# Filling the experts' pipeline: where the attention's products and additions stand among its first slots

## What was changed

On TensorE two more products stand ahead of the slots, and each slot's products come behind the slot's own instructions and are those of chunks two further on. GpSimd's weights come behind the slot as well and two further on. VectorE adds two chunks ahead of a slot and the rest of the slot's chunks inside it, behind the normalisation's sums. The aggregation of the statistics of pairs 1 to 3 moves from slot -3 to slot -2, directly ahead of their variance. The variance's matmul of the first pair is issued between products 9 and 10, as before.

```diff
-def steps(eng, ahead, step, between=None):
+def steps(eng, ahead, step, between=None, behind=None):
     for s in range(-ahead, SIDES):
-        if between and s <= 0:
+        if between:
             between(s)
         step(*divmod(s, SIDES))
+        if behind:
+            behind(s)
...
-            for i in range(APPLY_FIRST + 2):
+            for i in range(APPLY_FIRST + 4):
                 apply.weights(pool, i)
 
-            def between(s):
-                for i in apply_at(s, 2):
+            def behind(s):
+                for i in apply_at(s, 4):
                     apply.weights(pool, i)
-            steps(pool, 8, step, between)
+            steps(pool, 8, step, behind=behind)
...
-            for i in range(APPLY_FIRST):
+            for i in range(APPLY_FIRST + 2):
                 if i == PER + 1:
                     first.mean_mm(pe)
+                elif i == PER + 2:
+                    first.variance_mm(pe)
                 apply.product(pe, i)
-            first.variance_mm(pe)
 
             def between(s):
-                for i in apply_at(s):
-                    apply.product(pe, i)
                 if s == -2:
                     rest_of.mean_mm(pe)
                 elif s == -1:
                     rest_of.variance_mm(pe)
-            steps(pe, 8, step, between)
+
+            def behind(s):
+                for i in apply_at(s, 2):
+                    apply.product(pe, i)
+            steps(pe, 8, step, between, behind)
...
+            def attend(chunks):
+                for i in chunks:
+                    apply.add(dve, i)
+                    apply.stats(dve, i)
+
...
                 if live(i):
                     norm.sums(dve, i, two)
+                if isinstance(i, int):
+                    attend(apply_at(SIDES * k + u)[2:])
                 weigh(k, u, 1, 4)
...
             def between(s):
-                for i in apply_at(s):
-                    apply.add(dve, i)
-                    apply.stats(dve, i)
-                if s == -3:
+                attend(apply_at(s)[:2])
+                if s == -2:
                     rest_of.aggregate(dve, apply)
-                elif s == -2:
                     rest_of.variance(dve)
                 elif s == -1:
                     rest_of.factors(dve)
```

## The computation

```python
# layer 0, attention, on the normalised x; softmax over the tokens
xs = xs + Q @ KV                      # the product and the addition that are moved
x_gn = group_norm(xs, gn_weight, gn_bias)      # statistics over a whole image and group
x = x + x_gn
# layer 0, experts, on tokens t of x
n = layernorm(t)
top_p, top_i = top_k(softmax(n @ router_w + router_b), 2)
t = t + sum_k top_p[k] * (n @ expert_w[top_i[k]] + expert_b[top_i[k]])
```

## The kernel as it stood

| | |
|---|---|
| median of three runs | 809.17 us |
| the profiled execution's own time | 810.02 us |
| its span in the trace | 808.2 us |
| granted TensorE clock, mean | 0.942 |
| TensorE matmul busy | 695.3 us (86%) |
| VectorE busy | 647.4 us (80%) |
| ScalarE busy | 472.6 us (58%) |
| GpSimd busy | 449.7 us (56%) |

### Its profile

One profiled execution on the slowest core, in us unless ns is written; L12 is line 12 of the kernel. 1 busy time (PEld: TensorE's weight loads), 2 busy tenths in 40 slices (PEclk: granted clock), 3 DMA queues, 4 the chain that ended last, 5 costly groups with the idle time before them and its releaser, 6 DMA issues. The chain is left out here.

```text
span 808.2 us, 17264 instructions
## 1 busy us (share of the span) xinstructions
PE 695.3 (86%) x4149; PEld 402.8 (50%) x4176; DVE 647.4 (80%) x1898; ACT 472.6 (58%) x1040; POOL 449.7 (56%) x903
## 2 busy tenths in 40 slices
PE   5999997587699999999999886999995999977980
PEld 3666664223544444444344224777773455536860
DVE  4999997699687887878878755777754999978987
ACT  2666664037677777777775222666660465556980
POOL 3555553434477776777767643655540666650570
PEclk9999998599699999999999996999995999998995
DMA  5222210003444544544444202222200544420019
GB/s 178 76 65 77 66 53 1 27 1 115 127 125 129 129 108 130 129 130 122 112 130 104 53 1 91 80 78 78 78 15 25 186 181 179 162 101 1 1 45 372
DMA packets 40672, 78.00 MB, mean 97 GB/s; under 512 B 5424, under 2 KB 5552, under 8 KB 40496
## 3 DMA queue, kind: packets, MB, share of 16 engines
q1 hardware_dynamic: 40624, 77.46, 30.5%
HBM read 18.71 MB, written 16.78 MB: 44 GB/s over the span
## 5 line engine op out<-in xcount | busy, mean ns | idle before, releaser
L312 POOL TENSOR_TENSOR YA<-YA 128x512 f32<-128x512 f32 x96 | 100.1, 1042 | 106.2 <-DVE YA L299 76.6
L1057 DVE TENSOR_TENSOR YA<-PS,YA 128x512 f32<-128x512 f32 x192 | 125.4, 683 | 23.0 <-PE PS L962 16.1
L266 DVE BATCH_NORM_STATS2 YA<-PS 128x6 f32<-128x64 f32 x768 | 109.3, 214 | 35.2 <-PE PS L258 33.8
L982 PE MATMUL PS<-YA 128*64 128x512 f32 x512 | 123.8, 605 | 0.0
L905 ACT ACTIVATE YA<-YA,small 64x256 f32 (+1 forms) x128 | 107.6, 841 | 4.6 <-DVE small L717 1.3
L844 POOL TENSOR_TENSOR YA<-YA 128x512 f32<-128x512 f32 x64 | 81.5, 1277 | 41.2 <-ACT YA L895 41.2
L303 ACT ACTIVATE YA<-YA,W 128x8 f32<-128x8 f32 x96 | 28.5, 297 | 83.3 <-POOL YA L286 83.3
L258 PE MATMUL PS<-W,YA 128*128 128x128 f32 x384 | 62.5, 289 | 16.7 <-DMA YA<-x_dram 7.7
L258 PEld LDWEIGHTS PS<-W,YA 128*128 128x128 f32 x384 | 48.8, 149 | 53.7 <-issue 42.5
L962 PE MATMUL PS<-YA 128*128 128x512 bf16 x171 | 62.6, 388 | 8.5 <-DVE YA L1057 2.9
L895 ACT COPY YA<-PS 128x512 f32<-128x512 f32 x64 | 37.6, 588 | 54.6 <-PE PS L982 52.2
(11 more groups left out here) (191 smaller groups left out, 1561.2 us busy)
## 6 DMA issues: line engine op xcount, KB each, us to landing
YA<-x_dram SPq DMA_DIRECT2D x64, 256.0 KB, 2.8
X<-YA SPq DMA_DIRECT2D x64, 256.0 KB, 2.3
YA<-YA SPq DMA_DIRECT2D x128, 128.0 KB, 2.4
YA<-X SPq DMA_DIRECT2D x32, 256.0 KB, 2.3
x_scratch<-YA SPq DMA_DIRECT2D x32, 256.0 KB, 2.2
out_dram<-X SPq DMA_DIRECT2D x16, 512.0 KB, 4.9
W<-wpk_dram SPq DMA_DIRECT2D x1, 1032.0 KB, 6.9
YA<-mpk_dram SPq DMA_DIRECT2D x1, 778.0 KB, 5.9
```

The source lines that it names most:

```text
L266: ins = nc.vector.bn_stats(side.st[par][:, 6 * g:6 * (g + 1)], side.tok[par][:, g * C:(g + 1) * C])
L312: nc.gpsimd.tensor_tensor(views(side.xT[four]), views(side.xT[four]), groups(side.rstd[par]), ALU.mult).then_inc(s.norm, 1)
L982: mm = nc.tensor.matmul(moP[h * C:(h + 1) * C, :], mw("WE")[:, e * C:(e + 1) * C], xg[2 * e + h], start=False, stop=(e == E // 2 - 1), ski ...
L1057: nc.vector.tensor_tensor(xg[q], gbD[q % 2][:, :], dup[four][q % 2], ALU.mult).then_inc(s.xgd, 1)
```

## Timing with the edit

About level: a run takes 0.39% less time than it did.

The changed kernel takes 805.94 us, the median of seven runs (805.13 to 806.58), against 809.17 us before (seven runs, 807.78 to 810.63). The ratio is 0.9961, with a 95% interval from 0.995 to 0.9971: 3.2 us faster.

The account below looks back on a forecast made before the run. VectorE was taken to bound the kernel where the change acts. Terms of 1.2 us (wait), 1.2 us (aggregation) and 0.3 us (room) sum to 2.7 us: 809.2 - 2.7 = 806.5 us, range 804.9 to 808.6 us.

Parts of the forecast that it names:

- VectorE bounds the kernel where the change acts: In the slot from 185.4 to 192.1 us VectorE is busy 5.96 of 6.70 us, TensorE only 5.35.
- The wait of the logits for ScalarE's root: Inside the normalisation: two additions and statistics between sums and logits cover 0.61 us in about two slots, 1.2 us.
- The aggregation behind the reciprocal: At the fill's end: VectorE's aggregation, 1.18 us, comes behind the first pair's reciprocal, so the gates start 1.2 us earlier.
- Room behind the reciprocal takes the moved work: VectorE idles 2.3 of 7 us from 206 and 3.7 of 7 from 213, so moved work fits: 0.3 us.
- Each turn and centring ahead of two products: On TensorE in the slots: ScalarE and GpSimd get the following chunks earlier; no time of its own given.
- The way to a slower end: Late products cost VectorE 0.7 us in each of five slots, low TensorE clock 1.2 us: 811.5 us; slower 0.08.

## Review

### Why the prediction was right, and which of its terms were mis-sized

The kernel went from 809.17 to 805.94 us (ratio 0.9961, 0.995 to 0.9971). The main cause is VectorE's shorter way to the reciprocal of the first pair's gates, which starts GpSimd's gates and, 5.7 us on, the experts' matmuls: measured from the first product of the attention's application, the reciprocal started 56.75 us on before and 53.45 after. Two things shorten it. One is that three aggregations of the group norm moved behind it: with these put back ahead of it the changed kernel took 807.42 us, 1.5 more, and moved alone they took the kernel before from 809.12 to 807.05 us. The other is that the additions are split around the sums together with TensorE's new order. How the 3.30 us divide depends on which is taken away: 1.37 for the aggregations and 1.93 for the rest with the aggregations put back (54.82), 0.84 and 2.46 with the aggregations moved alone (55.91). Another 0.61 us came behind the reciprocal (19.01 to 18.40 us up to the first addition to X), which makes the 3.91 us between the traces; the medians show 3.2.

- VectorE bounds the kernel where the change acts: this step was right. Its time without work from the first addition that belongs to a slot to the reciprocal fell from 2.72 to 1.04 us, and 1.2 us put back ahead of the reciprocal cost 1.5 us by the median.
- The wait of the logits for ScalarE's root, twice 0.61 us, is covered, for 1.2 us: the wait did go, but that pays only together with TensorE's new order, and the term was too small. Measured, the split with TensorE's order gave 1.93 us up to the reciprocal with the aggregation early and 2.46 with it late; by the medians 1.7 us and 1.1 us, the latter not clear of the noise. The waits named by the trace fell from 1.6 us (1.2 for the root, 0.4 for products) to 0.2, which is 1.4. VectorE's busy time fell by 1.70 us, of which the aggregation is 1.18. The other 0.5 us are starts: an instruction that needs neither another engine nor the result of the one directly ahead is recorded as starting while that one is still running (the logits at 192.63, the statistics before them ending at 192.71), and each wait loses that overlap. There are 35 such starts in the changed kernel's stretch and 29 before.
- The aggregation behind the reciprocal, for 1.2 us: right for the change, 1.37 us in the traces and 1.5 by the medians. Moved alone in the kernel before it made 2.1 us by the median (807.05 us). In the traces that is 0.84 up to the reciprocal, as VectorE then waited 0.45 us for squares, and 0.97 behind it, in a stretch in which TensorE was back at full clock sooner.
- Room behind the reciprocal takes the moved work, for 0.3 us more: right in kind, 0.61 us. The variance's wait for the mean was 0.75 us, as said under 1 us. The mean's matmul itself waited 5.62 us on TensorE for the aggregation, which the prediction didn't name. Neither delayed the turn of the first gates, which waited for GpSimd last (1.15 us).
- Each turn and centring ahead of two products, so ScalarE and GpSimd get the chunks earlier, told as a bonus: this step was misjudged. TensorE's order is not a bonus but one half of a pair. With VectorE's part alone and the old order on TensorE the kernel took 812.57 us; in the trace of its fastest run (809.64 us) the sums waited 5.0 us for squares. With the new order and no split it took 810.82 us, although the aggregation was late, since VectorE waited 3.2 us for products that stood behind the turn of a chunk into tokens. With the aggregation moved alone it took 807.05 us, so each half by itself loses 5.5 and 3.8 us. The forecast treated the two as terms to be added; the sum came near because the change has both.
- The way to a slower end (products come late, 0.7 us in each of five slots, and TensorE stays longer at the low clock) didn't happen: VectorE waited 0.2 us for products from 170 to 206 us, and the mean granted clock from the reciprocal to the first addition to X was 0.76, against 0.75 before. The late products are, however, just what the kernel without the split showed, in four waits of up to 1.28 us. It was the additions behind the sums that closed this way.
- So the forecast of 806.5 us lay 0.6 us above the measured time, with the sum of 2.7 us against 3.2. In the traces all three terms were too small, the wait by 0.7, the aggregation by 0.2 and the room by 0.3 us; they add up to 3.91 us there, of which the medians show 3.2.

The Trainium skill, page "PSUM — Partial Sum Buffer", section "Engine vs sequencer instructions", says that the queues of ScalarE, VectorE and GpSimd are strictly first in, first out, and that matmuls start and complete in program order. The traces agree: in the kernel without the split the products stood behind a turn that waited 0.99 us for ScalarE, though they needed nothing from it.

What stays open: why the stretch from the reciprocal to the first addition to X differs by up to 1.03 us between kernels. The granted clock goes with it in all six traces. Counted from the reciprocal's start, TensorE was back at full clock after 10.7 us where the stretch was 18.04 us long, and after 11.2 where it was 18.18; 12.2 and 12.1 go with 18.40 and 18.62, 13.0 with 19.01 (the kernel before) and 13.6 with 19.07. But no run changed the clock alone. TensorE's order without either part of VectorE's was not run, and GpSimd's order was never changed apart from TensorE's, so what is said here of TensorE's order holds for the two together.

### What to carry to other kernels

When a queue of independent work fills a pipeline's start, place it on every engine together: a piece moved behind a pipeline step on the engine that consumes it also has to move behind that step's producer, and the other way round, or the engines wait for each other in a ring. With the aggregation late, one half alone lost 5.5 us, the other alone 3.8, and both together were 1.1 us ahead, a gain that the runs' spread doesn't set apart from noise. Look for the one instruction that starts the chain to the bottleneck engine, here a 0.25 us reciprocal, and move all that the chain doesn't need behind it; that alone was worth 1.5 to 2.1 us. Where a wait of VectorE is covered, expect somewhat more than the wait itself, as the overlap of neighbouring instructions comes back too (here 0.5 us besides 1.4 us of waits).

### What the runs showed of the hardware

Most VectorE instructions that need neither another engine nor the result of the one directly ahead start 0.08 to 0.09 us before the end that the trace records for that one. One that reads what the instruction directly ahead has written starts 0.03 to 0.04 us behind its end. The changed kernel shows both in its additions and statistics:

```profile
170.99 0.69 DVE L672 BATCH_NORM_STATS2 small<-YA 128x6 f32<-128x512 f32 x1
171.60 0.67 DVE L668 TENSOR_TENSOR YA<-YA,PS 128x512 f32<-128x512 f32 x1
```

The addition starts 0.08 us before the statistics end (171.68). Those read the addition ahead of them, which ran from 170.26 to 170.95, and start 0.04 us behind it. The order of VectorE's instructions and the waits between them decide how often the overlap occurs; between the two kernels that was 0.5 us up to the reciprocal.

The granted clock changes what a matmul takes in the first full slots. In the kernel before, TensorE had 3.12 us without work ahead of the turn at 215.64 and worked at 0.50 from 218 to 222 us. There the centring of a chunk took 2.13 us at clock 0.50 (from 218.79) and 1.15 us at full clock (from 228.67), and the turn 1.06 us (from 221.13) against 0.60 (from 229.86). With the aggregation moved alone, GpSimd's first gate came 0.9 us earlier (208.96 for 209.88), and the clock was back by 220 instead of after 222.
